# The flag pass of an edge sort takes fp32 hits and fp32 column sums

### What is the reference?

```python
edge_index = jnp.stack([src, dst])
x = _layernorm(x + _L0_gnn_ref(x, edge_index, edge_weight), axis=-1)     # 10 propagation steps
x = _layernorm(x + _L1_gnn_ref(x, src, dst, edge_weight, L1_gnn_weight, L1_gnn_bias), axis=-1)
x = _layernorm(x + _L2_gnn_ref(x, edge_index, L2_gnn_W, L2_gnn_b), axis=-1)
x = _layernorm(x + _L3_gnn_ref(x, edge_index, edge_attr_40, ...), axis=-1)
# in a propagation step:
msg = jax.ops.segment_sum(norm[:, None] * h[col], row, num_segments=N_NODES)
h_new = (1.0 - ALPHA) * msg + ALPHA * x
```

### What does the change do?

The masked look-up of the flag pass is written to the fp32 tile `hit`, which so far only the rank pass used, and no longer to an fp16 tile; the column sums take the fp32 column of ones. Values are 0 or 1 in either type. The rank pass is untouched.

```diff
@@ -192,7 +192,6 @@
-        hit16 = [arena16(17024 + b * GC, GC) for b in range(2)]
@@ -1340,7 +1339,7 @@
                         dve.wait_ge(s_bc[h], n * 16 + 16)
-                        pick(h, hit16, s_dhit[h])
+                        pick(h, hit, s_dhit[h])
@@ -2025,7 +2024,7 @@
                         settled(pe)
-                        column_sums(h, hit16, cj[:, J_EARLIER:J_EARLIER + 1], s_sum[h])
+                        column_sums(h, hit, cf[:, K_ONE:K_ONE + 1], s_sum[h])
```

### What does the profiler show before the change?

The page is one execution under the profiler, slowest core; times in us unless marked ns, Lnnn a source line. Parts: engine busy times, 40 slices in busy tenths (PEclk is TensorE's granted clock), DMA queues, the critical chain, the costliest instruction groups (busy, mean ns, idle before and its releaser), DMA issues.

```text
span 3123.3 us, 46342 instructions
## 1 busy us (share of the span) xinstructions
PE 2143.9 (69%) x14270; PEld 1736.2 (56%) x14270; DVE 1926.6 (62%) x4177; ACT 822.0 (26%) x1652; POOL 1822.1 (58%) x1744
## 2 busy tenths in 40 slices
PE   7897799924898644547887978869787674533211
PEld 6665577713777534436766767657576563423211
DVE  7898999912555677766566565676666775212213
ACT  7886333300211222222222222222222221101000
POOL 7798777876767710017346364463643617677774
PEclk9998899967999655555555555555555555555555
DMA  2342344426333245453343433444334432322100
GB/s 64 70 86 56 86 99 96 102 60 191 86 80 78 62 138 144 119 183 90 118 146 106 147 103 104 150 114 143 105 105 137 119 96 50 98 60 61 24 25 9
DMA packets 257230, 305.21 MB, mean 98 GB/s; under 512 B 152868, under 2 KB 192052, under 8 KB 256950
## 3 DMA queue, kind: packets, MB, share of 16 engines
q1 hardware_dynamic: 160358, 174.67, 19.6%
q10 hardware_dynamic: 44304, 77.63, 7.9%
q0 software_dynamic: 52416, 51.15, 7.8%
HBM read 181.03 MB, written 126.39 MB: 98 GB/s over the span
## 4 chain that ended last, share of the span: by engine, by line
PE 34%; DVE 18%; POOL 13%; issue 12%; ACT 6%; DMA 3%; DVEq 1%; POOLq 0%; SPq 0%; ACTq 0%
PE ps L2206 9%; POOL d_sorted L759 5%; PE ps L2219 4%; POOL out L759 4%; PE ps L2173 4%; PE ps L2194 2%; PE ps L2159 2%; POOL mid L755 2%; POOL shared L755 2%; PE ps L2204 2%; DVE lns L1596 2%; PE ps L2098 2%; PE ps L2132 2%; PE ps L2196 2%; PE ps L2128 1%
## 5 line engine op out<-in xcount | busy, mean ns | idle before, releaser
L755 POOL DMA_INDIRECT shared<-d_table,pidx x280 | 306.6, 1095 | 754.2 <-issue 469.8
L755 POOL DMA_INDIRECT shared<-in_node_table,idx x392 | 501.7, 1280 | 132.4 <-issue 119.4
L2206 PE MATMUL ps<-shared,same_s 128*128 128x48 f32 (+1 forms) x1792 | 408.3, 414 | 138.5 <-ACT same_s L1168 138.5
L2206 PEld LDWEIGHTS ps<-shared,same_s 128*128 128x128 f32 x1792 | 395.5, 330 | 159.2 <-issue 151.7
L755 POOL DMA_INDIRECT mid<-d_table,pidx x280 | 331.8, 1185 | 85.4 <-issue 85.4
L2196 PE MATMUL ps<-same,shared 128*48 (+3 forms) x1792 | 156.2, 220 | 313.2 <-DVE shared L1643 313.2
L2196 PEld LDWEIGHTS ps<-same,shared 128*48 128x48 f32 (+1 forms) x1792 | 150.8, 196 | 352.5 <-issue 352.1
L1973 PE MATMUL ps<-same 128*128 128x128 f16 x4116 | 248.4, 221 | 34.0 <-DVE same L1453 18.4
L1973 PEld LDWEIGHTS ps<-same 128*128 128x128 f16 x4116 | 238.2, 99 | 45.7 <-issue 45.3
L759 POOL DMA_INDIRECT d_sorted<-shared,idx x196 | 203.0, 1036 | 66.0 <-issue 52.3
L1294 DVE TENSOR_SCALAR same<-xt,early 128x896 f16<-128x896 f16 x588 | 225.3, 454 | 15.2 <-PE ps L1973 15.1
(11 more groups left out here) (309 smaller groups left out, 3911.6 us busy)
## 6 DMA issues: line engine op xcount, KB each, us to landing
same<-d_hilo SPq DMA_DIRECT2D x112, 224.0 KB, 3.5
d_table<-late SPq DMA_DIRECT2D x60, 343.0 KB, 2.3
late<-in_x_dense ACTq DMA_DIRECT2D x28, 672.0 KB, 4.5
xt<-in_x_turned ACTq DMA_DIRECT2D x28, 672.0 KB, 7.1
out<-late ACTq DMA_DIRECT2D x28, 672.0 KB, 4.2
shared<-d_y SPq DMA_DIRECT2D x46, 336.0 KB, 3.3
d_z<-late SPq DMA_DIRECT2D x46, 336.0 KB, 3.0
d_pref<-late SPq DMA_DIRECT2D x42, 343.0 KB, 2.8
```

The costliest lines, as they stand in the source:

```text
L755: pool.indirect_dma_start(dst, None, table, bass.IndirectOffsetOnAxis(ap=index, axis=0), bounds_check=rows - 1, oob_is_err=False).then_inc ...
L2206: mm(dst, same_s[:, k * P:(k + 1) * P], msg_f[:, u, k * width:(k + 1) * width], start=(k % GR == 0), stop=False)
```

### How fast was the old version?

| | |
|---|---|
| median of three runs | 3142.69 us (3142.09 to 3147.59) |
| the profiled execution | 3124.85 us, span 3123.3 us |

### What happened to the run time?

Run time went down by 1.2%.

The changed kernel takes 3106.15 us (median of 4 runs, 3101.99 to 3107.72) against 3142.39 us (median of 4, 3138.85 to 3147.59): a ratio of 0.9881, 95% interval 0.9864 to 0.9898, or 36.2 us less. 3131 us had been forecast.

A forecast was written before the change was run, and what follows sets the result against it. GpSimd's late gathers, held in the flag pass, were taken to bound the scatters' start. Scatters some 14 us sooner, less about 2 us for slower scatters, gave 3143 - 12 = 3131 us, range 3122 to 3154 us.

The forecast's parts named there:

- VectorE's fp32 write costs nothing: Flag pass, masked multiply: writing fp32 adds no VectorE time, since it takes 1.14 us with fp32 out in the rank pass.
- the longer sums make TensorE set a period near 7.1 us: Flag pass, column sums: 0.31 us becomes 1.62 us; the added 1.31 us uses up 0.34 us of waiting, leaving about 0.97 us.
- move the ranks by 27 us: Flag and rank passes: about 0.97 us a group over 28 groups makes the ranks about 27 us later.
- this shift is absorbed: Between ranks and scatters: some 42 us of slack, ranks ready at 366.5 us and picked up at 408.4 us, absorb 27 us.
- VectorE's waiting frees GpSimd: Flag pass: VectorE idling about 0.97 us before each multiply opens a window of about 2.1 us for gathers.
- three cases: Flag-pass gathers: the lock breaks or more than two fit, exactly two fit, or one per longer group; chance of slower 0.20.
- two gathers to a group: Flag pass: if exactly two gathers fit, gathering ends about where it did and nothing changes; chance of within 0.2% 0.26.
- the scatters then start some 14 us sooner: GpSimd's scatters: they start when the first ranks are there, 394 us, some 14 us sooner; chance of faster 0.54.
- the scatters lose 2 us beside the rank pass: GpSimd's scatters: they run slower beside the rank pass, taking about 2 us off the gain.
- The worst case: Flag pass: one gather per longer group, gathers end later by the full shift, about 3168 us; chance of slower 0.20.

### Why was the prediction right in kind and wrong in size?

**The cause.** GpSimd's gathers of node rows take 1.0 to 1.2 us each when nothing holds them. In most of the flag pass of the kernel before, VectorE's back-to-back fp16 comparisons held them for 5.83 us, one gather to a group, in an unbroken series. These gathers were the path: GpSimd's scatters went out some 14 to 16 us after its last gather, and 43 to 72 us after the first ranks were ready (366.6 us to 409.5 us in one trace of the kernel before, 365.4 us to 437.4 us in another). fp32 column sums slow TensorE by about 1.4 us a group, so that VectorE has to wait some 0.7 us ahead of its multiply; the series of held gathers breaks; the gathers are done at 300.0 us in place of 395.3 or 421.4 us; and the scatters start as soon as the ranks are ready, at 395.7 us. The kernel takes 3106.15 us in place of 3142.39 us. The same came of fp16 sums made seven times over (3097.66 us) and of a second multiply on VectorE with TensorE left alone (3098.57 us). It did not come of the fp32 write alone (3135.16 us), and two more comparisons on VectorE in each group made it worse (3158.88 us). A slower step off the path gave the step on the path room.

**How a series holds itself.** One group of the kernel before: a held gather, the two times seven comparisons that it spans, and the next group's multiply.

```profile
198.39 5.83 POOL L755 DMA_INDIRECT shared<-in_node_table,idx  x1 [0.30 <-issue]
...
198.93 2.63 DVE L1294 TENSOR_SCALAR same<-xt,early 128x896 f16<-128x896 f16 x7
...
201.47 2.62 DVE L1300 TENSOR_SCALAR same<-same,cf 128x896 f16<-128x896 f16 x7
...
204.00 1.15 DVE L1305 SCALAR_TENSOR_TENSOR same<-same,cf,ps 128x896 f16<-128x896 f16 x1
```

The gather ends 0.2 us after the multiply begins; 0.3 us later the next begins, some 0.5 us into a multiply of 1.15 us; it gets about 0.63 us, and then the comparisons hold it until the next multiply. Three kernels stretched the time without comparisons from 1.15 us: to 1.5 to 1.6 us (multiply and 0.31 to 0.45 us of waiting), to 1.7 to 1.9 us (multiply and 0.58 to 0.76 us), or to about 1.9 us (two multiplies). A gather that begins 0.5 us into it then has about the 1.0 us that it takes, or more; that this is why the series breaks is a reading of these times that no run tested by itself. Single gathers were still caught: one of 2.82 us in the changed kernel, and three, of 2.46 to 6.03 us, beside two multiplies; but the next one was free. The one in the changed kernel ended at 154.44 us, 0.12 us after the comparisons had stopped and 0.63 us before the multiply began, so it is the end of the comparisons and not the multiply that lets a gather go.

The Trainium skill, page "SBUF — State Buffer", section "SBUF: two separate sides", says that descriptors of a DMA issued from GpSimd are written by GpSimd and that VectorE in a two-port mode locks it out while the instruction runs. The traces agree on who holds whom; they disagree on how long, for a gather stayed held for 5.83 us across fourteen comparisons of some 0.37 us each. That the comparisons run in such a mode no run here shows.

**Step by step.** The forecast was 3131 us, 12 us less than before.

- That VectorE's fp32 write costs nothing: right, 1.15 us either way.
- That the longer sums make TensorE set a period near 7.1 us and move the ranks by 27 us: right, 6.99 us, and the first chunk's ranks came at 394.2 us where 394 us was forecast.
- That this shift is absorbed by the time for which the ranks lay waiting for GpSimd, and that VectorE's waiting frees GpSimd: right. It was forecast as one of three cases (the series breaks, two gathers to a group, one to a group); it broke, with none over 5 us left. The forecast gave gathers outside the flag pass as 1.0 to 1.45 us apart; they last 1.0 to 1.2 us and start 1.3 us or more apart, which changes nothing in the sum.
- That the scatters then start some 14 us sooner: **this is the step that failed**, and not by the side of the changed kernel, which came out at 395.7 us. It took the pick-up of the ranks at 408.4 us in one traced execution for the kernel before. There the series began at 161.65 us; in a second trace of the same program it began at 125.92 us, and the scatters started at 437.45 us, 41.7 us after those of the changed kernel. The sign stood in plain sight: the traced execution took 3124.85 us, while the timed runs took 3142.09 us and more. The sum subtracted a gain read from a fast execution from the median of slower ones. Of the 52 runs of the kernel before, 12 took 3124.85 us or less, so this trace was in part an unlucky draw, and so were the four runs of the comparison, all at 3138.85 us or more. Against the first trace the forecast holds: the scatters start 13.8 us sooner, and the work behind them 8.2 us sooner.
- That the scatters lose 2 us beside the rank pass: 5.6 us by the traces (313.4 us from the first to the last start in place of 307.8 us), of which 3.7 us is that 196 scatters were busy 206.7 us in place of 203.0 us.
- The worst case, a series that goes on with longer groups, at 3168 us: it did not come with the change, but two more comparisons a group built it, at 3158.88 us.

**What stays open.** What catches the first gather: from 120 to 160 us of the first trace gathers of 1.0 to 1.2 us ran beside the very comparisons that later held them. The fastest run of the kernel before took 3086.59 us, about what it would be if the scatters had started with the first ranks (an estimate: 3124.85 less the 42 us for which the ranks waited is 3083 us); that run was not traced. Between the start of the work behind the scatters and the end of the kernel, the eight traces differ by up to 14 us (2356.6 to 2370.9 us by the spans) without regard to what was changed, and the cause of that was not looked for; it is 9.7 us of the 17.9 us between the first trace and the changed kernel's.

### What carries over to other kernels?

Before a trace is priced, set its own time beside the timed runs: where it lies outside their range, it shows one draw of something that varies, and the size of a gain has to come from more than one trace. Where GpSimd issues gathers beside a VectorE that runs short fp16 comparisons without a gap, look at the spacing of the gathers; if they come at VectorE's period, the gathers are held, and a VectorE group with 0.3 to 0.45 us of idle time, or with 0.8 us more of an operation that doesn't hold GpSimd, may be worth more than a full VectorE. An engine that is slowed off the path is not merely harmless: ask what the engines that now wait for it let through.

### What was not expected of the hardware?

- One program, with the same data, took from 3086.59 to 3154.06 us. A stretch of its GpSimd work has two ways to run, and it fell into the slow one at 161.65 us in one trace and at 125.92 us in another, 15.0 us apart in time; the ends of the spread were not traced. The kernels whose groups break the series spread over 5.7 us in 4 runs (changed), 7.0 us in 4 (sums seven times) and 9.4 us in 10 (second multiply), while the kernel before spread over 67.5 us in 52.
- The slow way feeds itself: each held gather's end sets the start of the next, so one caught gather cost all that followed until the pass was over, up to 24 instructions in the kernel before.
- The kernel with two more comparisons a group spread least of all, 3156.80 to 3160.46 us in 4 runs; its one trace has the series from 125.94 us on. With the sums made three times it began at 125.95 us, with the fp32 write alone at 145.47 us.
